# Cross-attention softmax: causal mask added on VectorE, one exponential per head on ScalarE with bias and row sum

### What is the reference?

```python
qh = (q @ w_q.T).reshape(b, n, H, D_K).transpose(0, 2, 1, 3)      # H = 16, D_K = 64, n = 128
kh = (k @ w_k.T).reshape(b, n, H, D_K).transpose(0, 2, 1, 3)
vh = (v @ w_v.T).reshape(b, n, H, D_V).transpose(0, 2, 1, 3)
scores = jnp.einsum('bhid,bhjd->bhij', qh, kh) / math.sqrt(D_K)
scores = jnp.where(causal[None, None], scores, -jnp.inf)
attn = jax.nn.softmax(scores, axis=-1)
out = jnp.einsum('bhij,bhjd->bhid', attn, vh)
...
return out @ w_o.T
```

### Which lines change?

In cross-attention alone TensorE no longer multiplies the identity by the mask ahead of the scores. The queries are scaled by 1/8 when ScalarE copies them out of PSUM. VectorE adds the mask while it moves the scores to the probability buffer, and takes the negated maximum from there. ScalarE runs one exponential for each of the four heads with the negated maximum as bias, and its accumulator gives the row sum. The score bank is free after the addition. Self-attention stays as it was.

```diff
@@ TensorE
-            def scores(ph, i, t, mask):
-                b, q = ph.tile(t)
-                wait_if(pe, ph.subbed, i * ph.T + max(t - 1, 0))
-                mm(ps_s[t % 2][:, :], ident_b[:, :], mask[:, :, :], start=True, stop=False)
-                for s in range(2):
-                    pair = 2 * q + s
-                    last = mm(ps_s[t % 2][:, s * 2 * P:(s + 1) * 2 * P], q_t[:, pair, b * T:(b + 1) * T],
-                              k_t[:, pair, b, :, :], start=False, stop=s == 1)
-                last.then_inc(ph.s_ready, 1)
+            def pair_scores(ph, i, t, s, start, stop):
+                b, q = ph.tile(t)
+                pair = 2 * q + s
+                return mm(ps_s[t % 2][:, s * 2 * P:(s + 1) * 2 * P], q_t[:, pair, b * T:(b + 1) * T],
+                          k_t[:, pair, b, :, :], start=start, stop=stop)
...
-                scores(X, i, t, mask_c)
+                wait_if(pe, X.masked, i * T2 + max(t - 1, 0))
+                pair_scores(X, i, t, 0, True, True)
+                pair_scores(X, i, t, 1, True, True).then_inc(X.s_ready, 1)
@@ ScalarE
+            def b_exp(i, t):
+                act.wait_ge(X.maxed, i * T2 + t + 1)
+                for h in range(TH):
+                    p = prob[:, t % 4, h * P:(h + 1) * P]
+                    last = nc.scalar.activation(p, p, ACT.Exp, bias=mx[:, t % 4, h:h + 1],
+                                                accum_out=sm[:, t % 4, h:h + 1])
+                last.then_inc(X.exped, 1)
...
-                copy(q_t[:, 2 * c:2 * c + 2, :], ps_p[c % 2][:, :].rearrange("p (j n) -> p j n", j=2)
-                     ).then_inc(X.q_ready, 1)
+                nc.scalar.activation(q_t[:, 2 * c:2 * c + 2, :], ps_p[c % 2][:, :].rearrange("p (j n) -> p j n", j=2),
+                                     ACT.Copy, scale=SCALE).then_inc(X.q_ready, 1)
@@ VectorE
+            def b_mask_max(i, t):
+                dve.wait_ge(X.s_ready, i * T2 + t + 1)
+                prob_free(X, i, t)
+                p = prob[:, t % 4, :].rearrange("p (h k) -> p h k", h=TH)
+                tt(p, ps_s[t % 2][:, :].rearrange("p (h k) -> p h k", h=TH), mask_c[:, :, :], ALU.add
+                   ).then_inc(X.masked, 1)
+                dve.wait_ge(X.masked, i * T2 + t + 1)
+                nc.vector.tensor_reduce(mx[:, t % 4, :], p, AX_X, ALU.max, negate=True).then_inc(X.maxed, 1)
+
+            def b_recip(i, t):
+                dve.wait_ge(X.exped, i * T2 + t + 1)
+                nc.vector.reciprocal(rc[:, t % 4, :], sm[:, t % 4, :]).then_inc(X.rc_ready, 1)
```

More of the change, by code:

```diff
@@ L126, in __init__ @@
         self.kd_ready = sem(tag + "_kd_ready")
+        self.masked = sem(tag + "_masked")
     def tile(self, t):
@@ L419, in a_s @@
                 pe.wait_ge(A.qk_ready, 4 * i + 2 * (t // NB) + 2)
-                scores(A, i, t, mask_w)
+                wait_if(pe, A.subbed, i * T1 + max(t - 1, 0))
+                mm(ps_s[t % 2][:, :], ident_b[:, :], mask_w[:, :, :], start=True, stop=False)
+                pair_scores(A, i, t, 0, False, False)
+                pair_scores(A, i, t, 1, False, True).then_inc(A.s_ready, 1)
             def a_out(i, b):
@@ L699, in x_hi, with a_exp @@
                 copy(ph.norm.xh[:, :, :], ps_x[:, :].rearrange("p (c n) -> p c n", c=DC)).then_inc(ph.xh_ready, 1)
-            def exp(ph, i, t):
-                act.wait_ge(ph.subbed, i * ph.T + t + 1)
-                nc.scalar.activation(prob[:, t % 4, :], prob[:, t % 4, :], ACT.Exp, scale=SCALE).then_inc(ph.exped, 1)
+            def a_exp(i, t):
+                act.wait_ge(A.subbed, i * T1 + t + 1)
+                nc.scalar.activation(prob[:, t % 4, :], prob[:, t % 4, :], ACT.Exp, scale=SCALE).then_inc(A.exped, 1)
+            def b_exp(i, t):
[5 more added lines that the diff above has]
+                last.then_inc(X.exped, 1)
             def pt_copy(ph, i, t):
@@ L762, in a_step @@
                 n = i + 1
-                exp(A, i, 0)
-                exp(A, i, 1)
+                a_exp(i, 0)
+                a_exp(i, 1)
                 if isinstance(i, int) and i == 0:
@@ L771, in a_step @@
                 x_hi(A, n)
-                exp(A, i, 2)
+                a_exp(i, 2)
                 o_hi(A, i, 0)
                 pt_copy(A, i, 1)
-                exp(A, i, 3)
+                a_exp(i, 3)
                 o_hi(A, i, 1)
@@ L873, in b_step @@
             def b_step(i, n, m, mo):
-                exp(X, i, 0)
-                exp(X, i, 1)
-                exp(X, i, 2)
+                b_exp(i, 0)
+                b_exp(i, 1)
+                b_exp(i, 2)
                 b_v(i, 1, 0)
@@ L881, in b_step @@
                 pt_copy(X, i, 0)
-                exp(X, i, 3)
+                b_exp(i, 3)
                 if n is not None:
@@ L889, in b_step @@
                     abs_sum(0)
-                exp(X, i, 4)
+                b_exp(i, 4)
                 pt_copy(X, i, 1)
@@ L893, in b_step @@
                     x_hi(C, m)
-                exp(X, i, 5)
+                b_exp(i, 5)
                 o_hi(X, i, 1)
@@ L900, in b_step @@
                     c_hi(mo, 1)
-                exp(X, i, 6)
+                b_exp(i, 6)
                 o_hi(X, i, 2)
@@ L905, in b_step @@
                     abs_sum(2)
-                exp(X, i, 7)
+                b_exp(i, 7)
                 o_hi(X, i, 3)
@@ L989, in x_lo, with prob_free @@
                    ALU.subtract).then_inc(ph.xl_ready, 1)
[L991 to L995, removed]
+            def prob_free(ph, i, t):
                 if t >= 4:
@@ L999, in max_sub, with a_max_sub, a_sum @@
                     dve.wait_ge(ph.transposed, (i - 1) * ph.T + ph.T - 3 + t)
+            def a_max_sub(i, t):
+                dve.wait_ge(A.s_ready, i * T1 + t + 1)
+                s = ps_s[t % 2][:, :].rearrange("p (h k) -> p h k", h=TH)
+                nc.vector.reduce_max(mx[:, t % 4, :], s, AX_X).then_inc(A.maxed, 1)
+                dve.wait_ge(A.maxed, i * T1 + t + 1)
+                prob_free(A, i, t)
                 tt(prob[:, t % 4, :].rearrange("p (h k) -> p h k", h=TH), s, bcast(mx[:, t % 4, :], P), ALU.subtract
-                   ).then_inc(ph.subbed, 1)
-            def row_sum(ph, i, t):
-                dve.wait_ge(ph.exped, i * ph.T + t + 1)
+                   ).then_inc(A.subbed, 1)
+            def a_sum(i, t):
+                dve.wait_ge(A.exped, i * T1 + t + 1)
                 nc.vector.reduce_sum(sm[:, t % 4, :], prob[:, t % 4, :].rearrange("p (h k) -> p h k", h=TH), AX_X
-                                     ).then_inc(ph.summed, 1)
-                dve.wait_ge(ph.summed, i * ph.T + t + 1)
-                nc.vector.reciprocal(rc[:, t % 4, :], sm[:, t % 4, :]).then_inc(ph.rc_ready, 1)
+                                     ).then_inc(A.summed, 1)
+                dve.wait_ge(A.summed, i * T1 + t + 1)
+                nc.vector.reciprocal(rc[:, t % 4, :], sm[:, t % 4, :]).then_inc(A.rc_ready, 1)
+            def b_mask_max(i, t):
[9 more added lines that the diff above has]
+                nc.vector.reciprocal(rc[:, t % 4, :], sm[:, t % 4, :]).then_inc(X.rc_ready, 1)
             def o_lo(ph, i, t):
@@ L1062, in a_step @@
                 n = i + 1
-                max_sub(A, i, 0)
-                max_sub(A, i, 1)
-                row_sum(A, i, 0)
+                a_max_sub(i, 0)
+                a_max_sub(i, 1)
+                a_sum(i, 0)
                 if not (isinstance(i, int) and i == 0):
                     resid(A, i - 1, ps_x)
-                row_sum(A, i, 1)
-                max_sub(A, i, 2)
+                a_sum(i, 1)
+                a_max_sub(i, 2)
                 x_lo(A, n)
-                max_sub(A, i, 3)
-                row_sum(A, i, 2)
+                a_max_sub(i, 3)
+                a_sum(i, 2)
                 a_rope(n, 0)
-                row_sum(A, i, 3)
+                a_sum(i, 3)
                 o_lo(A, i, 0)
@@ L1184, in b_step @@
                 first = m is None
-                max_sub(X, i, 0)
-                max_sub(X, i, 1)
-                row_sum(X, i, 0)
+                b_mask_max(i, 0)
+                b_mask_max(i, 1)
+                b_recip(i, 0)
                 if m is not None:
                     resid(X, i - 1, ps_x)
-                max_sub(X, i, 2)
-                row_sum(X, i, 1)
+                b_mask_max(i, 2)
+                b_recip(i, 1)
                 if m is not None:
@@ L1195, in b_step @@
                     x_stats(C, m)
-                max_sub(X, i, 3)
+                b_mask_max(i, 3)
                 if m is not None:
                     x_norm(C, m)
-                row_sum(X, i, 2)
+                b_recip(i, 2)
                 if ahead:
                     x_lo(X, i + 1)
-                max_sub(X, i, 4)
-                row_sum(X, i, 3)
-                max_sub(X, i, 5)
+                b_mask_max(i, 4)
+                b_recip(i, 3)
+                b_mask_max(i, 5)
                 if mo is not None:
```

(12 more changed lines are left out.)

### What does the profiler show before the change?

One profiled execution on the slowest core, in us unless ns is written; L12 is line 12 of the kernel. 1 busy time (PEld: TensorE's weight loads), 2 busy tenths in 40 slices (PEclk: granted clock), 3 DMA queues, 4 the chain that ended last, 5 costly groups with the idle time before them and its releaser, 6 DMA issues.

```text
span 641.5 us, 12420 instructions
## 1 busy us (share of the span) xinstructions
PE 588.1 (92%) x4274; PEld 505.1 (79%) x4274; DVE 459.6 (72%) x973; ACT 372.1 (58%) x723; POOL 255.4 (40%) x248
## 2 busy tenths in 40 slices
PE   2699899899889989979999999999999999999975
PEld 2588788788777868858988978988988898897765
DVE  5887797788776586885596498388479559549755
ACT  3767977887885385265356455456535535645531
POOL 2674475457445250144055044124315405404430
PEclk9999999999999999999999999999999999999999
DMA  8100001000000310000000000000001000000001
GB/s 294 54 35 34 0 34 33 0 33 33 23 23 6 123 43 1 2 16 2 1 18 1 1 18 2 1 0 16 0 0 65 16 0 0 17 2 0 18 1 34
DMA packets 10849, 15.97 MB, mean 25 GB/s; under 512 B 704, under 2 KB 8640, under 8 KB 10816
## 3 DMA queue, kind: packets, MB, share of 16 engines
q1 hardware_dynamic: 10816, 15.54, 7.2%
HBM read 13.44 MB, written 2.10 MB: 24 GB/s over the span
## 4 chain that ended last, share of the span: by engine, by line
PE 66%; DVE 13%; ACT 12%; issue 7%; POOL 1%; DMA 0%; ACTq 0%; DVEq 0%; POOLq 0%
PE ps_p L332 10%; PE ps_p L334 9%; PE ps_p L333 9%; PE ps_s L367 7%; ACT k_t L694 7%; PE ps_o L387 6%; PE ps_t L376 5%; ACT q_t L694 3%; DVE mx L994 3%; PE ps_p L474 3%; PE ps_x L332 3%; PE ps_x L333 3%; PE ps_x L334 2%; PE ps_p L475 2%; DVE sm L1005 2%
## 5 line engine op out<-in xcount | busy, mean ns | idle before, releaser
L1292 POOL TENSOR_TENSOR prob<-prob,rc 128x512 f32<-128x512 f32 x96 | 99.6, 1042 | 286.4 <-DVE rc L1008 286.3
L703 ACT ACTIVATE prob<-prob 128x512 f32<-128x512 f32 x96 | 59.7, 630 | 109.7 <-DVE prob L1000 109.4
L367 PE MATMUL ps_s<-k_t,q_t 128*128 128x256 f32 x384 | 99.4, 382 | 0.0
L994 DVE TENSOR_REDUCE mx<-ps_s 128x4 f32<-128x512 f32 x96 | 65.5, 683 | 29.3 <-PE ps_s L367 29.3
L367 PEld LDWEIGHTS ps_s<-k_t,q_t 128*128 128x128 f32 x384 | 73.9, 192 | 10.0
L1005 DVE TENSOR_REDUCE sm<-prob 128x4 f32<-128x512 f32 x96 | 64.8, 675 | 19.3 <-ACT prob L703 19.3
L1000 DVE TENSOR_TENSOR prob<-ps_s,mx 128x512 f32<-128x512 f32 x96 | 66.4, 692 | 6.4
L694 ACT ACTIVATE probT<-ps_t 128x512 f32<-128x512 f32 x96 | 57.1, 594 | 19.2 <-PE ps_t L376 18.6
L1013 DVE TENSOR_TENSOR ol<-ps_o,oh 128x256 fp32r<-128x256 f32 x96 | 39.5, 413 | 37.0 <-ACT oh L694 36.5
L376 PE MATMUL ps_t<-const,prob 128*128 128x128 f32 x384 | 60.7, 281 | 0.7 <-POOL prob L1292 0.6
L694 ACT ACTIVATE k_t<-ropec 32x256 f32<-32x256 f32 x128 | 53.0, 414 | 6.3 <-POOL ropec L1299 4.8
(11 more groups left out here) (140 smaller groups left out, 1676.4 us busy)
## 6 DMA issues: line engine op xcount, KB each, us to landing
stage<-wx SPq DMA_DIRECT2D x8, 512.0 KB, 3.3
craw<-ctxT SPq DMA_DIRECT2D x8, 256.0 KB, 2.5
out<-x_sb SPq DMA_DIRECT2D x8, 256.0 KB, 2.2
x_sb<-x SPq DMA_DIRECT2D x1, 1792.0 KB, 12.9
w1raw<-wqkv SPq DMA_DIRECT2D x3, 512.0 KB, 6.4
fraw<-wfcT SPq DMA_DIRECT2D x1, 1024.0 KB, 4.9
fraw<-wprojT SPq DMA_DIRECT2D x1, 1024.0 KB, 7.5
woraw<-wout SPq DMA_DIRECT2D x1, 512.0 KB, 8.1
```

Of the source, the lines that this page charges most:

```text
L367: last = mm(ps_s[t % 2][:, s * 2 * P:(s + 1) * 2 * P], q_t[:, pair, b * T:(b + 1) * T], k_t[:, pair, b, :, :], start=False, stop=s == 1)
L703: nc.scalar.activation(prob[:, t % 4, :], prob[:, t % 4, :], ACT.Exp, scale=SCALE).then_inc(ph.exped, 1)
L994: nc.vector.reduce_max(mx[:, t % 4, :], s, AX_X).then_inc(ph.maxed, 1)
L1292: tt(p, p, bcast(rc[:, t % 4, :], P), ALU.mult).then_inc(ph.normed, 1)
```

### What were the times without the change?

| what | value |
|---|---|
| time, median of 3 (lowest to highest) | 644.6 us (643.11 to 646.41) |
| the profiled execution: its span | 641.5 us |
| TensorE matmul busy | 588.1 us, 92% |
| TensorE weight loads busy | 505.1 us, 79% |
| VectorE busy | 459.6 us, 72% |
| ScalarE busy | 372.1 us, 58% |
| GpSimd busy | 255.4 us, 40% |
| chain that ended last | TensorE 66%, VectorE 13%, ScalarE 12%, issue 7% |

### Faster or slower?

Change in run time: +0.54%.

The changed kernel takes 648.35 us (median of 13 executions, 646.08 to 651.95) against 644.79 us for the kernel before in the same jobs (13 executions, 642.46 to 646.43): a ratio of 1.0054, 95% interval 1.0035 to 1.0073. It is slower by 3.6 us. The profiled execution has a span of 649.0 us, the one of before 641.5 us.

A forecast was written before the change was run, and what follows sets the result against it. TensorE was taken to bound cross-attention, with ScalarE taking over as the limit in tiles 3 to 6. Removing the mask product gains 14.7 us (630 us alone), ScalarE's waits return 8 to 10: 639 us, range 630 to 648.

The forecast's parts named there:

- 8 to 10 us of loss against 14.7 us of gain: Cross-attention: TensorE's added waits for ScalarE, about 1 us per step, give back 8 to 10 of 14.7 us from the mask product.
- TensorE sets the pace: Cross-attention, one steady step of two batches: TensorE is busy 54.18 of 55 us at the full granted clock.
- the mask product is 0.23 us per tile, 14.7 us in all: Cross-attention chain of waits: the product holds 0.23 us of every score tile, 64 tiles make 14.7 us; alone, 630 us.
- VectorE's addition and maximum cost what subtraction and maximum did: Cross-attention softmax on VectorE: these two cost the same as before, while a row sum of 675 ns per tile goes.
- ScalarE takes about 1.5 us per tile, 55 to 60 us in all: Cross-attention tiles: four exponentials with accumulator reads, perhaps 1.5 us against 0.63; about 0.9 us more per tile, 55 to 60 in all.
- One exponential was sized at 250 ns: ScalarE in cross-attention: a 128-column exponential is about 250 ns, judged from 379 ns for 256 columns and 630 for 512.
- In tiles 3 to 6 ScalarE becomes the limit: Tiles 3 to 6: longer exponentials ahead of the copies fill ScalarE to about 10 of 10 us; TensorE waits 1 us more per step.
- this holds for every step: All cross-attention steps: TensorE's wait of about 1 us more per step, giving back some 8 to 10 us in all.
- the clock costs nothing: Cross-attention: TensorE was read at the full granted clock; the forecast sum has no term for a clock fall.
- In the last step shorter VectorE and longer ScalarE work cancel: Last step, where no projections fill TensorE: shorter VectorE work and longer ScalarE work about cancel.
- The strongest way to the other side: Tiles 3 to 6: reads and exponentials don't overlap, 2 us new waiting every step, last step 4 us longer; about 650 us.

### Why was the prediction wrong?

The prediction was 639 us, 5.8 us faster, with a range of 630 to 648. The kernel takes 648.35 us, 3.6 us slower than before. The main cause is ScalarE's part of the change: four exponentials with bias and accumulator per tile in place of one. With that part alone undone (one exponential per tile, no bias, the row sum back on VectorE), and the mask still off TensorE, the kernel takes 635.3 us. The part costs 13.0 us, more than the 9.6 us that the rest gains. The prediction set 8 to 10 us of loss against 14.7 us of gain, so both terms missed: against this split the gain was put 5 us too high and the loss 3 to 5 us too low.

A step below is the cross-attention of two sequences; steps 3 to 6 are alike and are called steady. Step times are read from profiled executions, one of each kernel.

What was said, and what the runs showed:

- TensorE sets the pace, and the mask product is 0.23 us per tile, 14.7 us in all. Too much: 0.23 us was read in one tile and carried to all 64. In the chain of waits of the kernel before the product stands in only 38 of the 64 tiles, five of eight in a steady step, and holds 8.7 us in all. Its removal was measured only together with VectorE's new order: 9.6 us faster with one exponential per tile, and a steady step shrinks by 1.1 us, which is what five products hold, not by the 1.8 us of eight.
- VectorE's addition and maximum cost what subtraction and maximum did. Right: 687 and 686 ns.
- ScalarE takes about 1.5 us per tile, 55 to 60 us in all. Nearly right: 1.6 us, and 60 us more busy time in all. One exponential was sized at 250 ns and takes 393, of which 93 ns are its bias operand, but more of it and of its read overlaps with its neighbours than was allowed for.
- In tiles 3 to 6 ScalarE becomes the limit, and TensorE waits about 1 us more per step. Right for the steps it was read from: steps 3 to 6 go from 52.1 to 51.4 us, a gain of 0.7 us out of 1.8, and TensorE's longest wait in such a step grew from 0.62 to 1.95 us.
- That this holds for every step is what failed: one steady step's loss was multiplied by eight. Of the cost of ScalarE's part, 12 us lie in steps 0 to 2 (154.99 us, and 142.96 us with that part undone), and 0.4 us in each steady step. With ScalarE's part alone put into the kernel before, without the bias, step 0 grew from 43.27 to 46.94 us and the steady steps stayed at 52.0. Steps 0 to 2 are built otherwise. In step 0 ScalarE also sums the absolute weights (four instructions of 1.06 us), and TensorE has no feed-forward work there to fill its waits. ScalarE is busy 14.33 of 14.64 us between the tiles' first and fifth product with the values on TensorE, and this piece grew from 11.17 to 14.64 us; in step 1 it grew from 11.99 to 13.43. Together that is 4.9 us, and all of it is waiting, as TensorE has slightly less to do in both. That the weight sums and the missing feed-forward work are what makes these steps worse is read from the order of the work; no run moved either.
- That the clock costs nothing failed too: the sum has no term for a fall of the granted clock. It was taken as 1.00 throughout, since the stretches read there, and every slice of the page of before to within its digit, showed that. After the longer waits it falls to 0.50 while TensorE has its densest work: step 1's second half, from the fifth product with the values on, took 29.83 us instead of 27.14. With unread filler matmuls in the waits the second halves of steps 0 and 1 gave back 3.9 us. In step 2 the clock was 0.73, 0.50 and 0.91 in three stretches of 2 us, which is 1.7 us of lost work, and step 2 came out 1.7 us above a steady step's gain.
- In the last step shorter VectorE and longer ScalarE work cancel. Right at full clock: from step 7's start to the end it is 69.23 us before and 69.0 us in the changed kernel with the clock held by filler matmuls; without, 70.91.

So in the profiled executions the first three steps lose 8.5 us: 4.9 us of waits and about 5.6 us of clock, less 2.5 us that TensorE gains ahead of its first product with the values, and 0.4 us for step 2's waits, taken as a steady step's. The steady steps return 2.6 us and the end costs 1.7. That makes about 7.5 us, twice the difference of the medians, because the profiled execution of before, at a mean clock of 0.997, was almost undisturbed, and that of the changed kernel, at 0.981, was among its most disturbed. Over the executions the mean clock was 0.979 to 0.989 with the change and 0.986 to 0.999 before, and the time follows it: of before, those at 0.997 and above took 642.3 to 643.1 us, those at 0.986 took 646.4 to 648.3.

The strongest way to the other side was put at 650 us: accumulator reads and exponentials that do not overlap and queue up in tiles 3 to 6. They do queue up there, but they overlap (one head starts 0.39 us after the other, where an exponential of 393 ns and a read of 191 ns end to end would need 0.58). It charged 2 us to every step and 4 us to the last, where the loss lies in the first three. That its 650 us is close to the 648.35 measured is luck.

What stays open is the split of the 3.6 us between waits and clock. With filler in both kernels the changed one was still 2.7 us slower (647.05 against 644.32 us), but the filler itself was not equal in both, nor free. The step times point lower. At full clock the changed kernel is 3.3 us behind in step 0 (46.61 us, a step whose waits hide the filler, against 43.27) and 0.5 us in step 1 (51.64 against 51.17), and ahead by about 0.7 us in step 2, 2.6 us in the steady steps and 0.2 us at the end. That adds up to an estimate of 0.3 us: by it the added waits about use up the gain, and the clock makes the kernel slower. The executions fit that in part: at mean clocks of 0.986 to 0.988 the changed kernel took 646.1 to 648.6 us and the kernel before 645.7 to 648.3. No run settles it.

### What carries over to other kernels?

A stage with head and tail steps has to be priced step by step: a loss read in the steady step says nothing of the steps in which an engine carries one-time work or lacks its usual filler. What an instruction holds in the chain of waits is to be counted in every tile before it is multiplied: here 38 of 64 tiles had it there, and 9.6 of 14.7 us arrived even with one exponential per tile. Four small activations with bias and accumulator are not one large one with a free row sum: here they cost 1.6 us against 0.63, and the copies behind them in the same queue were what TensorE waited for. Where a change makes TensorE wait in short pieces ahead of a dense stretch, add the price of that stretch at half clock to the risk, and compare kernels over many executions, since the fall comes in some and not in others.

### What did the runs show of the hardware?

- An activation of 128 columns takes 300 ns without and 392 ns with a bias operand; with a bias, the accumulator read of 191 ns behind it adds about 0.09 us to the distance from one head to the next (0.39 us against 0.30 us), the rest overlaps.
- TensorE's clock fell to 0.50 in step 1 in the last of four waits of 2.07, 0.66, 1.17 and 1.52 us, with matmuls in between, and stayed there for 6 us although TensorE was busy throughout. In the final part it fell in the changed kernel and held in the profiled execution of before, with the same three waits of 1.87, 0.73 and 1.41 us in both.
- Filler matmuls in the early waits of the first three steps and in these three waits of the final part brought the executions of the kernel before from a spread of 5.9 us to one of 0.9 us and its median from 645.66 to 644.32 us; the interval of that ratio, 0.9959 to 1.0002, just includes no change.
